# Second normalisation on GpSimd, routing two tiles at a time, and a new order of the first score maxima

## Chip, cores and metric

One Trainium2 chip, one core of it. The metric is the device time of one launch in microseconds, the median of several executions. Each profile is of one execution.

## The reference

A two-layer model over x of 2 x 2048 tokens with 256 features, all in float32:

```python
xi = layernorm(x) @ Wi.T + bi
h  = tanh(xi[t] + h @ Wh.T + bh)          # a recurrence over 2048 tokens
x1 = x + h
n  = layernorm(x1)
q, k = n @ Wq, n @ Wk                     # 8 heads of 64
gl_v, gl_o = n @ Ws, n @ Wd               # 5 experts per head
v   = sum over the 2 best experts of sigmoid(gl_v) * (n @ Wv[e])
att = softmax(q k.T / 8) v
out = x1 + sum over the 2 best experts of gl_o of att @ Wo[e]
```

## The kernel before

**Recurrence.** The 2048 steps are cut into 64 chunks of 32 per sequence that run side by side, after 16 warm-up steps each. In step s (L = 32) TensorE multiplies the states (`h_part`), ScalarE takes tanh (`step`), and VectorE copies the input part of the next step into PSUM (`seed_inputs`). From step 16 on TensorE also turns a finished row back (`back_to_rows`), VectorE adds it to x (`add_row`) and takes its statistics (`measure`, semaphore `measured`). At the end VectorE compares last with first states (`diff`, `worst`, `flag`); every engine reads the flag, and only where it is set does an If branch run the recurrence again. `cleared` is what releases the rest.

**Second normalisation.** The 32 rows have four `PARTS` of eight. `statistics` is eight linked instructions of eight columns, `deviations` is thirteen, then comes `less`. VectorE does part 0 inside its recurrence loop, at steps 26 and 28; GpSimd does parts 1 to 3 after `cleared`. ScalarE's `normalise(s)` waits for its part (`norm2_known`).

**Tile loop.** For each of 16 tiles j, TensorE transposes the normalised rows, projects keys and queries at j = 4, 8, 12 (`project`), multiplies tokens with the expert and routing weights (`token_products`, two per tile), and from j = 5 on issues score maxima between them. `FIRST[-1]` are the last keys, projected after the loop.

**Maxima.** Softmax takes off, for each query, the greatest of its scores. One `maximum(m)` is two products of 128 queries with 512 keys for the two heads into the one buffer `mx_ps`; VectorE reduces it and frees it (`mx_free`), and TensorE's maximum m waits for `mx_free >= m`. A unit u has 16 of them; 32 units of 16 steps make the main loop of 512 steps. After a unit's last maximum VectorE reduces them to a shift, and TensorE spreads it (`spread_shift`). Unit 0's 16 maxima are all ahead of the main loop, the first 12 in the tile loop. Inside the main loop each pair of steps has two, and three where the list `AHEAD` has an entry.

**Routing.** Tiles go in groups, `ROUTED`. For group n VectorE compares logits of different experts (`compare(n)`, four instructions into `above`, behind `ranked >= n`), GpSimd adds and subtracts these (`count_ranks(n)`, eight linked instructions, then `ranked`), and VectorE makes gates (`sigmoids(n)`: an addition and a reciprocal; `choose(n)`: two instructions behind `ranked >= n + 1`, then `gates_ready`). GpSimd mixes values from them: `values(t, part)`, five instructions in four parts for tiles 2t and 2t + 1. All of these are in program order on their engines, in an order written out by hand: GpSimd's is ranks 0, values 0 and 1, ranks 1, values 2, ranks 2, values 3, ranks 3, values 4 and 5, ranks 4. VectorE's compares stand ahead of maxima 0, 4, 8, 12 and behind 15.

**Main loop.** A pair of steps has on TensorE one maximum, the scores of both steps, another maximum, work beside, the rest of the maxima, and the products with the values of the two steps before. ScalarE seeds PSUM with the shift and takes exponentials; VectorE and GpSimd add them up (`add_low`, `add_high`).

Of the kernel before, what the change touches and what calls it, by code (L numbers as in the profile page):

```python
# [8 lines left out]
ALU = mybir.AluOpType  # L9
# [48 lines left out]
ROUTED = [(0, 4), (4, 8), (8, 12), (12, 15), (15, 16)]  # L58
# [91 lines left out]
def layer(nc, x, wi_t, wh_t, bi, bh, wq, wk, w_tok, wo, out):  # L150
# [5 lines left out]
    with ExitStack() as ctx:  # L156
# [103 lines left out]
        back_again, added_again, dve_again, redone, cleared = sems("back_again", "added_again", "dve_again", "redone", "cleared")  # L260

# [90 lines left out]
        with nc.Block() as block:  # L352
# [115 lines left out]
            def _(pool):  # L468
# [104 lines left out]
                pool.wait_ge(ranks_set, E)  # L573
                pool.wait_ge(cleared, 1)
                for lo, hi in PARTS[1:]:
                    pool.wait_ge(measured, hi)
                    statistics(e, norm_link, lo, hi - lo)
                    deviations(e, norm_link, lo, hi - lo)
                    norm_link(e.tensor_tensor(less[:, lo:hi], mean[:, lo:hi], rstd[:, lo:hi], ALU.mult))
                    e.tensor_scalar(less[:, lo:hi], less[:, lo:hi], -1.0, None, ALU.mult).then_inc(norm2_known, 1)  # L580
# [24 lines left out]
            def _(eng):  # L605
                v = nc.vector

                def maximum(m):
# [3 lines left out]
                    if m % UNIT == UNIT - 1:  # L612
# [95 lines left out]
                lo, hi = PARTS[0]  # L708
                for s in range(WARM, L):
# [27 lines left out]
                with eng.If(again == 1):  # L737
# [4 lines left out]
                    eng.wait_ge(h_ready, 2 * (WARM + C * L))  # L742
                    links_again = [0]
# [12 lines left out]
                    statistics(v, link_again, lo, hi - lo)  # L756
                    deviations(v, link_again, lo, hi - lo)
                    v.scalar_tensor_tensor(less[:, lo:hi], mean[:, lo:hi], -1.0, rstd[:, lo:hi], ALU.mult, ALU.mult
                                           ).then_inc(redone, 1)
# [43 lines left out]
                compare(4)  # L803
                for g in range(0, STEPS + BLOCK, BLOCK):
# [21 lines left out]
            def _(pe):  # L826
# [20 lines left out]
                def maximum(m):  # L847
# [6 lines left out]
                    if m % UNIT == 0:  # L854
# [510 lines left out]
```

## Time and profile before

| | |
|---|---|
| median of 3 runs | 1591.97 us (1591.46 to 1593.42) |
| profiled execution | 1594.88 us, its span 1592.7 us |
| TensorE products busy | 1515.7 us, 95% |
| VectorE busy | 1067.1 us, 67% |
| ScalarE busy | 1238.3 us, 78% |
| GpSimd busy | 1308.5 us, 82% |
| mean granted clock of TensorE | 0.985 of full speed |
| recurrence | to about 117 us of the span |
| tile loop | 124 to 221 us |
| main loop | from 227 us |

The span runs from the first to the last instruction on the chip, and the execution's own time is 2.2 us more. Busy shares are means over stages with different limits; the lines of the timeline give for an instruction, or several merged ones, its start and duration, and in brackets how long its engine had been idle and what released it.

### The profile page before, as it was taken

What the parts mean: (1) busy time and instruction counts of PE and PEld (TensorE: products, weight loads), DVE (VectorE), ACT (ScalarE), POOL (GpSimd) and SP (SyncE); (2) the same over time, 40 slices, a digit from 0 to 9 for tenths busy, and PEclk for the clock granted to TensorE, in tenths of its full rate; (3) what the DMA queues carried; (4) which work ended last, traced back from release to release, by engine and by line L of the source; (5) the groups of instructions that cost most, each with busy time, mean ns of one, the idle gap of its engine ahead of it and who ended that gap; (6) DMA issues with size and microseconds to landing.
All of it is one profiled execution on the core that took longest, in us unless ns stands there. A gap on an engine that the chain in (4) does not pass through costs nothing.

```text
span 1592.7 us, 23315 instructions
## 1 busy us (share of the span) xinstructions
PE 1515.7 (95%) x7505; PEld 631.4 (40%) x7505; DVE 1067.1 (67%) x1423; ACT 1238.3 (78%) x1583; POOL 1308.5 (82%) x1162
## 2 busy tenths in 40 slices
PE   6978879999999999999999999999999999999997
PEld 6964333333333333333333333333333333333433
DVE  7155657777777777777777776667666677777532
ACT  4436537788888888888888888888888888888883
POOL 1005767789999999999999998888988989998766
PEclk9988969999999999999999999999999999999999
DMA  3006220111011101111111121111211101100112
GB/s 136 1 1 184 83 63 9 32 31 30 23 40 25 25 27 37 31 30 31 37 47 47 47 69 52 52 52 44 58 52 43 34 23 30 31 15 17 30 41 60
DMA packets 79688, 68.41 MB, mean 43 GB/s; under 512 B 34832, under 2 KB 74832, under 8 KB 79056
## 3 DMA queue, kind: packets, MB, share of 16 engines
q1 hardware_dynamic: 79568, 66.94, 14.9%
q8 instruction: 60, 0.98, 0.3%
q14 instruction: 60, 0.49, 0.1%
HBM read 50.55 MB, written 16.37 MB: 42 GB/s over the span
## 4 chain that ended last, share of the span: by engine, by line
PE 68%; ACT 9%; issue 4%; DVE 2%; POOL 1%; ACTq 0%; DVEq 0%
PE av L892 27%; PE s_ps L880 18%; ACT probs L1162 9%; PE mx_ps L859 8%; PE s_ps L843 7%; PE s_ps L946 2%; PE s_ps L900 2%; PE s_ps L906 2%; PE s_ps L932 1%; POOL sum_hi L571 1%; DVE tops L611 1%; DVE sum_ps L639 1%; PE mx_ps L946 1%; POOL mixed_o L545 0%; ACT s_ps L1190 0%
## 5 line engine op out<-in xcount | busy, mean ns | idle before, releaser
L611 DVE TENSOR_REDUCE tops<-mx_ps 128x2 f32<-128x1024 f32 x512 | 625.2, 1221 | 344.6 <-PE mx_ps L859 342.0
L571 POOL TENSOR_TENSOR sum_hi<-sum_hi,probs 128x512 f32<-128x512 f32 x448 | 573.2, 1279 | 109.8 <-ACT probs L1162 96.6
L1162 ACT ACTIVATE probs<-s_ps 128x1024 f32<-128x1024 f32 x512 | 497.5, 1022 | 168.7 <-PE s_ps L880 107.0
L1190 ACT ACTIVATE s_ps<-shift_t 128x1024 f32<-128x1024 f32 x510 | 515.1, 1024 | 44.6 <-DVE y L660 21.0
L880 PE MATMUL s_ps<-q_s,k_s 64*128 64x512 f32 x2048 | 491.8, 598 | 2.7 <-ACT s_ps L1190 2.3
L892 PE MATMUL av<-probs,v_sb 128*64 128x512 f32 x2048 | 491.9, 601 | 0.0
L859 PE MATMUL mx_ps<-k_hi,q_hi 64*128 64x512 f32 x1024 | 294.8, 572 | 19.4 <-DVE tops L611 18.2
L639 DVE TENSOR_TENSOR sum_ps<-probs,sum_ps 128x512 f32<-128x512 f32 x416 | 287.2, 690 | 35.4 <-ACT probs L1162 16.1
L880 PEld LDWEIGHTS s_ps<-q_s,k_s 64*128 64x128 f32 x2048 | 180.4, 186 | 158.8 <-ACT s_ps L1190 112.3
L892 PEld LDWEIGHTS av<-probs,v_sb 128*64 128x64 f32 x2048 | 132.7, 136 | 249.9 <-issue 231.3
L859 PEld LDWEIGHTS mx_ps<-k_hi,q_hi 64*128 64x128 f32 x1024 | 96.1, 184 | 339.4 <-DVE tops L611 228.1
L515 POOL TENSOR_TENSOR mixed_v<-xv_c,gates 128x640 f32<-128x640 f32 x128 | 159.2, 1266 | 11.9 <-DVE gates L783 11.1
L545 POOL TENSOR_TENSOR mixed_o<-o_rows,chosen 128x640 f32<-128x640 f32 x128 | 158.6, 1261 | 9.3 <-ACT o_rows L1214 4.0
L295 POOL TENSOR_TENSOR sm<-st 128x8 f32<-128x8 f32 x3 | 0.6, 211 | 116.8 <-DVEq L760 115.6
L522 POOL TENSOR_TENSOR mixed_v<-mixed_v 128x512 f32<-128x512 f32 x64 | 82.9, 1296 | 0.5
L556 POOL TENSOR_TENSOR acc<-acc,mixed_o 128x640 f32<-128x640 f32 x48 | 74.5, 1552 | 0.2
L551 POOL TENSOR_TENSOR acc<-acc,mixed_o 128x640 f32<-128x640 f32 x48 | 74.1, 1545 | 0.2
L843 PE MATMUL s_ps<-xn_t,w_odd 128*64 128x512 f32 x256 | 63.6, 618 | 3.0 <-ACT probs L1162 0.4
L843 PE MATMUL s_ps<-xn_t,w_even 128*64 128x512 f32 x256 | 61.3, 604 | 2.5 <-ACT probs L1162 0.4
L1236 ACT ACTIVATE h_t<-s_ps,bias 128x128 f32 (+1 forms) x86 | 27.2, 364 | 42.5 <-PE s_ps L984 42.4
L984 PE MATMUL s_ps<-h_t,wh_sb 128*128 128x128 f32 (+1 forms) x336 | 47.5, 286 | 6.9 <-DVE s_ps L694 3.6
L528 POOL TENSOR_TENSOR v_sb<-mixed_v 128x256 f32<-128x256 f32 x64 | 50.3, 786 | 4.2
(134 smaller groups left out, 1154.8 us busy)
## 6 DMA issues: line engine op xcount, KB each, us to landing
xv_c<-xv_dram SPq DMA_DIRECT2D x64, 320.0 KB, 3.1
shift_t<-shift_dram SPq DMA_DIRECT2D x29, 512.0 KB, 5.1
xv_dram<-tok_sb SPq DMA_DIRECT2D x32, 160.0 KB, 1.8
x_sb<-x SPq DMA_DIRECT2D x4, 1024.0 KB, 7.8
x_dram<-xn SPq DMA_DIRECT2D x8, 512.0 KB, 6.9
x<-x_dram SPq DMA_DIRECT2D x32, 128.0 KB, 2.3
out<-y SPq DMA_DIRECT2D x64, 64.0 KB, 2.1
acc_dram<-acc SPq DMA_DIRECT2D x4, 640.0 KB, 3.5
```

Source lines behind the costliest of these rows:

```text
L515: linked(e.tensor_tensor(mixed_v[:, j], xv_c[t % 3][:, j].unsqueeze(1).to_broadcast([P, 2, E, DH]), gates[:, p // PAIRS, 2 * n + j, p % PA ...
L522: linked(e.tensor_tensor(m[:, :, 0:4:2, :], m[:, :, 0:4:2, :], m[:, :, 1:4:2, :], ALU.add), v_link, v_links)
L545: linked(e.tensor_tensor(mixed_o[:, j], o_rows[:, 2 * batch + j].unsqueeze(2).to_broadcast([P, 2, E, DH]), chosen[:, 2 * batch + j].unsque ...
L571: e.tensor_tensor(a, a0, x, ALU.add).then_inc(hi_added, 1)
L611: v.tensor_reduce(tops[:, u % 2, i, c, :], mx_ps[:], AX.X, ALU.max).then_inc(mx_free, 1)
L639: v.tensor_tensor(to[:], x, former, ALU.add).then_inc(lo_added, 1)
L843: ins = mm(bank_of(key)[half, :], w_pair[p % 2][:, k, 0 if what == "k" else 1, half], tokens[:, k, :], start=(k == 0), stop=(k == DC - 1))
L859: ins = mm(mx_ps[:, h, :], q_hi[u % SLOTS][HALVES[h], i * P:(i + 1) * P], k_hi[p % 2][HALVES[h], c * CH:(c + 1) * CH], start=True, stop=True)
L880: mm(s_ps[2 * pair_of(g) + h], k_s[p % 2][HALVES[h], j * P:(j + 1) * P], q_s[u % SLOTS][HALVES[h], :], start=False, stop=True, skip_group_ ...
L892: ins = mm(av[HALVES[h], :], v_sb[p % 2][:, j, h, :], probs[g % PBUF][:, h, :], start=(j == 0), stop=(j == UNIT - 1))
L1162: a(probs[g % PBUF][:], s_pair[pair_of(g)][:], ACT.Exp, scale=SCALE).then_inc(exp_done, 2)
L1190: a(s_pair[pair_of(g)][:], shift_t[u % 2][:].bitcast(F32), ACT.Copy).then_inc(seed_in, 1)
```

## The change

The chain for parts 0 and 1 of the second normalisation goes to GpSimd and ahead of its reading of the flag; it is a function `normalisers` there, and VectorE's recurrence loop has none of it. Where the flag is set, GpSimd does both parts again in an If of its own. Routing groups are one of four tiles and six of two. VectorE's compares, sigmoids and choices are put at other maxima, and GpSimd's order is ranks 0, values 0 and 1, ranks 1, ranks 2, values 2, ranks 3, values 3, ranks 4, values 4, ranks 5, values 5, ranks 6. The last keys are projected and kept inside tile 15, ahead of the last tokens. Two maxima of the second unit (u = 1) are done ahead of unit 0's last four, 18 stand ahead of the main loop, and `AHEAD` loses its entries 2 and 8.

```diff
-ROUTED = [(0, 4), (4, 8), (8, 12), (12, 15), (15, 16)]
+ROUTED = [(0, 4), (4, 6), (6, 8), (8, 10), (10, 12), (12, 14), (14, 16)]
-MAXIMA_BESIDE = [(0,), (1,), (2,), (3,), (4,), (5,), (6,), (7,), (8,), (9, 10), (11,)]
-AHEAD = (2, 8, 16, 18, 20, 22, 32, 34)
+MAXIMA_BESIDE = [(0,), (1,), (2,), (3,), (4,), (5,), (6,), (7,), (8,), (9, 10), (11, 12, 13)]
+AHEAD = (16, 18, 20, 22, 32, 34)
+EARLY = 2
 def maxima_before(g):
-    return min(UNIT + g + sum(a < g for a in AHEAD), STEPS)
+    return min(UNIT + EARLY + g + sum(a < g for a in AHEAD), STEPS)
...
         def tile_of(m):
+            if UNIT - 4 <= m < UNIT - 4 + EARLY:
+                m += 4
+            elif UNIT - 4 + EARLY <= m < UNIT + EARLY:
+                m -= EARLY
             u, n = divmod(m, UNIT)
-            return (u, n // NCH, n % NCH) if u else (u, n % 4, n // 4)
+            return (u, n // NCH, n % NCH) if u >= 2 else (u, n % 4, n // 4)
...
+                def normalisers(link, lo, hi, known):
+                    statistics(e, link, lo, hi - lo)
+                    deviations(e, link, lo, hi - lo)
+                    link(e.tensor_tensor(less[:, lo:hi], mean[:, lo:hi], rstd[:, lo:hi], ALU.mult))
+                    e.tensor_scalar(less[:, lo:hi], less[:, lo:hi], -1.0, None, ALU.mult).then_inc(known, 1)
+                for lo, hi in PARTS[0:2]:
+                    pool.wait_ge(measured, hi)
+                    normalisers(norm_link, lo, hi, norm2_known)
+                pool.wait_ge(flagged, 1)
+                again = e.value_load(flag[0:1, 0:1], min_val=0, max_val=1)
+                with pool.If(again == 1):
...
                 pool.wait_ge(cleared, 1)
-                for lo, hi in PARTS[1:]:
+                for lo, hi in PARTS[2:]:
                     pool.wait_ge(measured, hi)
...
-                for n, ts in enumerate(((0, 1), (2,), (3,), (4, 5), ())):
+                for n, ts in enumerate(((0, 1), (), (2,), (3,), (4,), (5,), ())):
...
-                    if s == WARM + 10:
-                        eng.wait_ge(measured, hi)
-                        statistics(v, link, lo, hi - lo)
-                    elif s == WARM + 12:
-                        deviations(v, link, lo, hi - lo)
-                        v.scalar_tensor_tensor(less[:, lo:hi], mean[:, lo:hi], -1.0, rstd[:, lo:hi], ALU.mult, ALU.mult
-                                               ).then_inc(norm2_known, 1)
...
-                for m in range(UNIT):
-                    if m in (4, 8):
-                        compare(m // 4)
-                    elif m == 12:
-                        compare(3)
-                        sigmoids(3)
-                        choose(2)
+                for m in range(UNIT + EARLY):
+                    if m in (2, 4, 6, 8):
+                        compare(m // 2)
+                    elif m == 11:
+                        compare(5)
                     maximum(m)
-                    if m in (0, 4, 8):
-                        sigmoids(m // 4)
-                    elif m in (2, 7):
-                        choose(m // 4)
-                compare(4)
+                    if m in (0, 2, 4, 6, 8):
+                        sigmoids(m // 2)
+                    elif m == 11:
+                        sigmoids(5)
+                    if m in (2, 4, 6, 8):
+                        choose(m // 2 - 1)
+                    elif m == 11:
+                        choose(4)
+                compare(6)
...
                     if g == 2:
-                        sigmoids(4)
-                    elif g in (4, 6):
-                        choose(g // 2 + 1)
+                        sigmoids(6)
+                        choose(5)
+                    elif g == 6:
+                        choose(6)
...
+                        if j == JT - 1:
+                            project(FIRST[-1])
+                        for m in MAXIMA_BESIDE[j - 5][0:1] if 5 <= j else ():
+                            maximum(m)
                         token_products(B * (j - 1) + 1)
-                project(FIRST[-1])
-                for b in range(B):
-                    token_products(B * (JT - 1) + b)
-                for m in range(12, UNIT):
+                        for m in MAXIMA_BESIDE[j - 5][1:2] if 5 <= j else ():
+                            maximum(m)
+                token_products(B * (JT - 1))
+                maximum(MAXIMA_BESIDE[-1][2])
+                token_products(B * (JT - 1) + 1)
+                for m in range(14, UNIT + EARLY):
                     maximum(m)
```

## Rows read from the trace of the kernel before

**Rows 1.** Page, costliest groups: line, engine, instruction, tiles, count, busy, mean ns, idle before.

```profile
L859 PE MATMUL mx_ps<-k_hi,q_hi 64*128 64x512 f32 x1024 | 294.8, 572 | 19.4 <-DVE tops L611 18.2
...
L611 DVE TENSOR_REDUCE tops<-mx_ps 128x2 f32<-128x1024 f32 x512 | 625.2, 1221 | 344.6 <-PE mx_ps L859 342.0
...
L639 DVE TENSOR_TENSOR sum_ps<-probs,sum_ps 128x512 f32<-128x512 f32 x416 | 287.2, 690 | 35.4 <-ACT probs L1162 16.1
```

**Rows 2.** Timeline, recurrence: start, us, engine, line, instruction, tiles, count, idle before.

```profile
101.95 1.13 PE L984 MATMUL s_ps<-h_t,wh_sb 128*128 128x128 f32 x8 [0.21 <-ACT h_t L1236]
...
103.51 1.13 PE L984 MATMUL s_ps<-h_t,wh_sb 128*128 128x128 f32 x8 [0.21 <-ACT h_t L1236]
...
104.01 0.16 DVE L295 TENSOR_TENSOR sm<-st 128x8 f32<-128x8 f32 x1
...
111.38 2.07 PE L984 MATMUL s_ps<-h_t,wh_sb 128*128 128x128 f32 x8 [2.32 <-DVE s_ps L694]
...
116.86 0.60 DVE L723 TENSOR_TENSOR diff<-h_t 128x126 f32<-128x126 f32 x2
```

**Rows 3.** Timeline behind the flag: GpSimd's normalisation chain and TensorE's first transpose.

```profile
121.70 0.21 POOL L295 TENSOR_TENSOR sm<-st 128x8 f32<-128x8 f32 x1 [115.61 <-DVEq L760]
...
124.10 1.09 PE L953 MATMUL av<-ident,x_sb 128*128 128x128 f32 x4 [4.10 <-issue]
...
129.22 0.21 POOL L295 TENSOR_TENSOR sm<-st 128x8 f32<-128x8 f32 x1 [0.95 <-DVE st L704]
```

**Rows 4.** Timeline of GpSimd in the tile loop: ranks and values.

```profile
147.29 5.05 POOL L491 TENSOR_TENSOR rank<-rank,above 128x512 f32<-128x512 f32 x4 [4.44 <-DVE above L770]
...
152.41 1.62 POOL L491 TENSOR_TENSOR rank<-rank,wh_sb 128x256 f32<-128x256 f32 x2
...
158.69 2.48 POOL L515 TENSOR_TENSOR mixed_v<-xv_c,gates 128x640 f32<-128x640 f32 x2 [3.45 <-DVE gates L783]
...
163.40 0.73 POOL L531 TENSOR_TENSOR v_sb<-v_sb,mixed_v 128x256 f32<-128x256 f32 x1
...
226.59 0.75 POOL L491 TENSOR_TENSOR rank<-rank,wh_sb 128x64 f32<-128x64 f32 x2
```

**Rows 5.** VectorE in routing: timeline, and groups by shape.

```profile
147.58 1.49 DVE L770 TENSOR_TENSOR wh_sb<-logit 128x256 f32<-128x256 f32 x1
...
156.56 1.23 DVE L611 TENSOR_REDUCE tops<-mx_ps 128x2 f32<-128x1024 f32 x1 [0.60 <-PE mx_ps L859]
...
L776 DVE RECIPROCAL gates<-gates 128x320 f32<-128x320 f32 x3 | 6.5, 2153 | 0.1
```

**Rows 6.** Timeline of TensorE in the tile loop, at the score maxima.

```profile
171.77 0.50 PE L859 MATMUL mx_ps<-k_hi,q_hi 64*128 64x512 f32 x2 [0.64 <-DVE tops L611]
...
175.52 0.49 PE L859 MATMUL mx_ps<-k_hi,q_hi 64*128 64x512 f32 x2
...
196.82 0.80 PE L859 MATMUL mx_ps<-k_hi,q_hi 64*128 64x512 f32 x2 [3.77 <-DVE tops L611]
...
203.44 0.49 PE L859 MATMUL mx_ps<-k_hi,q_hi 64*128 64x512 f32 x2
...
214.20 0.79 PE L859 MATMUL mx_ps<-k_hi,q_hi 64*128 64x512 f32 x2 [3.54 <-DVE tops L611]
...
220.86 1.94 PE L868 MATMUL s_ps<-ident_r,shift 128*128 128x128 f32 x8 [1.64 <-DVE shift L618]
```

**Rows 7.** Timeline of TensorE, first instructions of pairs of steps, main loop.

```profile
233.72 0.50 PE L859 MATMUL mx_ps<-k_hi,q_hi 64*128 64x512 f32 x2
...
256.10 0.50 PE L859 MATMUL mx_ps<-k_hi,q_hi 64*128 64x512 f32 x2 [2.03 <-DVE tops L611]
...
259.33 0.79 PE L859 MATMUL mx_ps<-k_hi,q_hi 64*128 64x512 f32 x2
...
264.28 0.50 PE L859 MATMUL mx_ps<-k_hi,q_hi 64*128 64x512 f32 x2
...
268.68 0.49 PE L859 MATMUL mx_ps<-k_hi,q_hi 64*128 64x512 f32 x2
```

More of the change, by code:

```diff
@@ L344, in tile_of, with last_of @@
         def tile_of(m):
+            if UNIT - 4 <= m < UNIT - 4 + EARLY:
+                m += 4
+            elif UNIT - 4 + EARLY <= m < UNIT + EARLY:
+                m -= EARLY
             u, n = divmod(m, UNIT)
-            return (u, n // NCH, n % NCH) if u else (u, n % 4, n // 4)
+            return (u, n // NCH, n % NCH) if u >= 2 else (u, n % 4, n // 4)
+        def last_of(m):
+            if m < 2 * UNIT - 1:
+                return 0 if m == UNIT + EARLY - 1 else None
+            return m // UNIT if m % UNIT == UNIT - 1 else None
         def tail_rows(f):
@@ L573, in _, with norm_link_again @@
                 pool.wait_ge(ranks_set, E)
+                def normalisers(link, lo, hi, known):
[9 more added lines that the diff above has]
+                with pool.If(again == 1):
+                    links_again = [0]
+                    def norm_link_again(ins):
+                        links_again[0] += 1
+                        ins.then_inc(norm2_again, 1)
+                        pool.wait_ge(norm2_again, links_again[0])
+                    pool.wait_ge(cleared, 1)
+                    for lo, hi in PARTS[0:2]:
+                        normalisers(norm_link_again, lo, hi, redone)
                 pool.wait_ge(cleared, 1)
-                for lo, hi in PARTS[1:]:
+                for lo, hi in PARTS[2:]:
                     pool.wait_ge(measured, hi)
[L577 to L580, printed above, removed]
+                    normalisers(norm_link, lo, hi, norm2_known)
                 pool.wait_ge(back, L)
                 e.memset(wo_sb[0:DH, 2, :], 0.0).then_inc(consts, 1)
-                for n, ts in enumerate(((0, 1), (2,), (3,), (4, 5), ())):
+                for n, ts in enumerate(((0, 1), (), (2,), (3,), (4,), (5,), ())):
                     count_ranks(n)
@@ L611, in maximum @@
                     v.tensor_reduce(tops[:, u % 2, i, c, :], mx_ps[:], AX.X, ALU.max).then_inc(mx_free, 1)
-                    if m % UNIT == UNIT - 1:
+                    if last_of(m) is not None:
                         if u >= BY_TENSOR + 2:
@@ L707, in _ @@
                 seed_inputs(WARM, WARM + WARM)
-                lo, hi = PARTS[0]
                 for s in range(WARM, L):
@@ L742, in _ @@
                     eng.wait_ge(h_ready, 2 * (WARM + C * L))
+                    eng.wait_ge(norm2_known, 2)
                     links_again = [0]
@@ L755, in _ @@
                             link_again(v.bn_stats(st[:, s, :], xn[:, s, :]))
[L756 to L759, printed above, removed]
                 eng.sem_inc(cleared, 1)
@@ L853, in maximum @@
                         pe.wait_ge(added, L)
-                    if m % UNIT == 0:
+                    if m % UNIT == 0 or m < UNIT + EARLY:
                         pe.wait_ge(kept, PROJECTIONS["q", p, u % NCH] + 1)
-                    if m % PAIR < (NCH if u else UNIT):
+                    if m % PAIR < NCH or m < UNIT + EARLY:
                         pe.wait_ge(kept, PROJECTIONS["k", p, c] + 1)
@@ L1085, in _ @@
                             back_to_rows(s)
-                        if 5 <= j:
-                            for m in MAXIMA_BESIDE[j - 5]:
-                                maximum(m)
+                        if j == JT - 1:
+                            project(FIRST[-1])
+                        for m in MAXIMA_BESIDE[j - 5][0:1] if 5 <= j else ():
+                            maximum(m)
                         token_products(B * (j - 1) + 1)
-                project(FIRST[-1])
-                for b in range(B):
-                    token_products(B * (JT - 1) + b)
-                for m in range(12, UNIT):
+                        for m in MAXIMA_BESIDE[j - 5][1:2] if 5 <= j else ():
[4 more added lines that the diff above has]
+                for m in range(14, UNIT + EARLY):
                     maximum(m)
@@ L1267, in _ @@
                             step(s % 2, r * L + (WARM + L + s), s + 1)
-                    act.wait_ge(redone, 1)
+                    act.wait_ge(redone, 2)
                 def normalise(s):
@@ L1296, in _ @@
                         tokens(B * (j - 1) + b)
+                        if b == 0 and j == JT - 1:
+                            a(ident_r[:], ident[:], ACT.Copy).then_inc(ident_copied, 1)
+                            keep(FIRST[-1])
                     for s in range(2 * j + 4, min(2 * j + 6, L)):
                         normalise(s)
-                a(ident_r[:], ident[:], ACT.Copy).then_inc(ident_copied, 1)
-                keep(FIRST[-1])
                 for b in range(B):
```

1 line of the change is left out of this document (added).

## The prediction

> **What bounds the kernel now.** I read the page first: its table of the span shows TensorE at nine tenths from the fifth slice to the last but one, at full granted clock. Its lines by cost come next: over all 512 score maxima TensorE idled 19.4 us in front of them, 18.2 of those for VectorE's reduction of the one buffer `mx_ps`, and one reduction takes 1.22 us [rows 1]. The timeline then says where those waits lie. From about 264 us two steps take 4.40 us without a wait to speak of [rows 7], so the loop runs at TensorE's own pace, and whatever moves the entry into that stretch moves the end by as much. The change acts on three places ahead of it: the recurrence (to 117 us), the tile loop with the routing (124 to 221 us), and the first ten steps of the main loop (227 to 264 us).
>
> **Part 1, normalisation off VectorE in the recurrence.** The recurrence runs at 103.51 − 101.95 = 1.56 us a step. At step 26 the eight linked instructions of `statistics` start on VectorE at 104.01, ahead of the copy that seeds the next step; at step 28 the fourteen of `deviations` and `less` follow, TensorE idles 2.32 us before 111.38 and then shows a product of 2.07 us where it was 1.13: the granted clock is at its lower level, 1.2 GHz of 2.4, after that idle time [rows 2]. Without them four more steps follow 103.51 at 1.56, so the last product starts at 109.75. The tail from a product to the vector instruction behind its row's statistics was 104.01 − 101.95 = 2.06, so `diff` starts at 111.81 instead of 116.86: 5.05 us earlier. I take −5.1, with −4.5 and −5.4 as ends (the lower clock coming in the last steps for another reason, or a shorter tail at full clock).
>
> What it adds: the same chain on GpSimd, 23 linked instructions, took 129.22 − 0.95 (idle) − 121.70 = 6.57 us for eight rows [rows 3]. Rows 0 to 7 are measured in step 24, two steps before the one that ends at 104.01, so at 100.9; the chain runs from about 101 to 107.7, beside the recurrence, and ScalarE asks for it only behind the flag (now about 113.8). Rows 8 to 15 are measured at about 113.5 and known at 120.1; ScalarE reads row 8 only two tiles later, about 131. GpSimd then reads the flag and jumps over the If; TensorE, behind its own jump over the same If, idled 4.10 us for nothing that the trace names [rows 3]. GpSimd is next needed when rows 16 to 23 are measured (129.22 − 5.1 = 124.1, which is 4.0 after 120.1), and had 4.44 us of idle time before the first ranks [rows 4], so a jump up to some 8 us costs nothing, and each us beyond it one. Cost taken: 0. One of these GpSimd instructions, 0.21 us [rows 3], could hold up a copy of the recurrence by its own length at most; the copy is out of the way before the next product, so I charge nothing, and three steps at 0.21 would be 0.6, the end of −4.5. All later times below are **in the clock of the trace before**; the 5.1 us come off at the end.
>
> **Part 2, routing in twos.** This is where I see a new wait. `compare(n)` overwrites `above` and waits for `ranked >= n`, so `compare(2)` waits for `count_ranks(1)`. Before, `compare(2)` stood at maximum 8. Now it stands ahead of maximum 4, while GpSimd still does values 0 and 1 ahead of `count_ranks(1)`.
> - VectorE before maximum 2 now does `compare(1)`: 640 columns. A two-input VectorE add of 512 columns takes 0.69 [rows 1], so the four instructions take about 1.05 beside an idle GpSimd. After it `sigmoids(1)` comes ahead of `choose(0)`: a reciprocal of 320 columns took 2.15, so 160 take 1.08, with its addition 1.4 [rows 5]. 0.60 of it falls into idle time that VectorE had there [rows 5]: `choose(0)` ends 1.9 late, and values 0 start at 160.6 instead of 158.69.
> - Values 0 took 163.40 + 0.73 − 158.69 = 5.44; twice that is 10.9 and some gaps: 171.6. Ranks of two tiles: pairs with 256, 192, 128 and 64 columns, 1.62 + 1.33 + 1.04 + 0.75 = 4.74 (the middle two on a line between the measured ones), with gaps 5.0. `count_ranks(1)` ends at 176.6 [rows 4].
> - `compare(2)` from 176.75: its first two instructions 0.65, its last two beside `count_ranks(2)`. Beside 512-column GpSimd instructions such a one of 256 columns took 1.49 [rows 5]. With GpSimd instructions of 0.8 I take 0.9 each, in all 2.45 (ends: 1.05 unblocked, 3.6 at the row's price). Maximum 4 is reduced by 180.4.
> - TensorE wants to issue maximum 5 at 171.1 (in the trace 171.77, after 0.64 of waiting) and gets the buffer at 180.5. A tile takes 175.52 − 171.77 = 3.75. In the trace a wait of 3.77 before 196.82 was followed by maxima of 0.80 instead of 0.49, and the tile's work of 3.75 took until 203.44: 6.62, so 2.9 lost at the lower level [rows 6]. After 9.4 us of idle I charge the same 2.9: maximum 6 at 180.5 + 3.75 + 2.9 = 187.1, 11.6 later than 175.52.
>
> In the Trainium skill, "SBUF — State Buffer", section on the engine ports, the pair of ports that VectorE and GpSimd share is an exclusive lock, taken by a vector instruction with two SBUF inputs against a GpSimd one that reads SBUF, and the loser blocks for a whole instruction. By that each late compare here waits up to one 0.8 us instruction and then runs; `compare(2)` would take 2.6. With shared bandwidth instead it would stay near 1.05, and the sum would be 1.4 us better. The row of 1.49 agrees with the lock.
>
> From there on nothing waits long. Maximum 7 is at 194.6 (a tile and two projections of 1.9 each), 8 at 198.4, 9 at 202.1, 10 at 204.0, 11 at 208.3 (keys now ahead of it), 12 at 210.2. Each later compare finds its ranks: 3 at 182.6 for 185, 4 at 194.4 for 196.7, 5 at 205.5 for 205.8, GpSimd being busy back to back. The old wait of 3.77 us at maximum 10, the 2.9 of slow clock behind it [rows 6] and a shorter wait before it are gone, because a four-tile `compare` no longer stands there. VectorE's `sigmoids(5)` and `choose(4)` after maximum 11 hold maximum 13 to 213.5 (1.4 of waiting); it was 214.20 before, with 3.54 of waiting.
>
> **Part 3, two maxima of unit 2 and last keys in front.** These are the second unit's first two (index u = 1), put ahead of unit 0's last four, so TensorE and VectorE work on them while the last keys are projected and kept; the two edits have one answer with part 2. Maxima 14 to 17 then go through the single buffer at 1.22 for the reduction and 0.6 for product and handover, 1.8 each, 2.1 at the lower clock (three took 6.3 from 214.20 to the shift's reduction before 220.86): the last is reduced at about 223.1, and `spread_shift(0)` starts at 223.3 instead of 220.86 [rows 6]. So parts 2 and 3 make this stretch **2.4 us longer**; ends 0.5 (unblocked compare, less slow clock) and 5.0 (every compare at the row's price, 2.1 for each of the four).
>
> **Part 4, first steps of the main loop.** Steps 2 and 8 had three maxima; now every pair has two, and the three-tile `choose(3)` at step 4 goes. From step 2 (233.72) to step 10 (259.33) the loop took 25.6 us, with a wait of 2.03 at 256.10 and the lower clock after it [rows 7]. In the new order VectorE ends the reductions at about 245.9, 250.5 and 255.7, holding TensorE 0.4 to 0.6 us a pair (its own need is 4 x 4.40 and a projection of 1.9, 19.5 in all), and step 10 comes 22.1 us after step 2. The pair at 259.33 took 4.95 for 4.40, 0.55 more. Sum 3.5 + 0.55: −4.0. Ends: −0.5 (`sigmoids(6)`, `choose(5)`, `choose(6)` blocked by GpSimd, the slow clock returns) and −6.6 (TensorE's own pace). Its cover until `choose(6)`: `count_ranks(6)` ends about 229, and step 6 is about 246. `compare(6)` lies beside the spread. Before `spread_shift(0)` TensorE is as idle as before, so the slow stretch behind it is left as it was.
>
> **Sum.** −5.1 + 2.4 − 4.0 = −6.7. The profiled execution took 1594.88 (span 1592.7, the rest around it), so it would take 1588.2. The median of the runs is 2.9 lower, 1591.97, and moves by the same: **1585.3**. A change under 0.2%, 3.2 us, can't be told from none here.
>
> **Rivals.**
> A, the wait of `compare(2)` does not bite (GpSimd ahead of my count). For it: 2-tile ranks are not in the trace. Against: values 0 and 1 alone are 10.9 us. Then GpSimd's chain is the floor: 160.6 with four values ahead of `compare(5)` (21.8), four `count_ranks` (19.8) and gaps ends at 202.6 against my 205.5, and behind it maximum 11 is reduced at 205, not 210. Sum −6.7 − 4.9 = −11.6: 1580.4.
> B, the main loop gives nothing back. VectorE still has 0.7 x 2 + 1.22 x 2 = 3.8 us a pair, of 4.4, and a blocked instruction of 256 columns ran to 1.49 [rows 5], so three such can fill a pair. With −0.5 for part 4 and 3.6 for part 2: −2.0, 1590.0.
> C, slower: the long wait at maximum 5 leaves TensorE at its lower clock for longer than one tile. Against it: full clock was back 6.6 us after 196.82; for it: the idle time is two and a half times as long. If it stays through maximum 8, 14.9 us of work cost 14.9 instead of 2.9; 1.4 is absorbed at maximum 13: +10.6, sum +3.9, 1595.9. It decides from some 11 us of work at half rate on.
> D, GpSimd's jump takes over 8 us: at 12 us, ranks, values and with them maximum 5 come 4 later, sum −2.7. I count it with C.
>
> **Chances.** Forecast 0.62 (its own range 1581.5 to 1588.8), A 0.13, B 0.15, C and D 0.10. Faster: 0.62 + 0.13 and a little of B, 0.77; same: 0.15; slower: 0.08 (part of C and D lands in the band). For 8 in 10 I take 1579.5 to 1590.5, which holds the forecast, A's value and B's value; C is left out.
>
> **What would show it.** Step 1: no VectorE `sm` rows between 90 and 117, product starts 1.56 apart to the end, `diff` near 111.8; GpSimd's first `sm` near 101. Step 2: one long wait for maximum 5, near 166 in the new clock, some 9 us, with VectorE idle ahead of a `compare` that GpSimd's `rank` releases, no long waits at maxima 9 and 10, `spread_shift` near 218.2. Step 4: step 10 starts 22 us after step 2, no wait of 2 us. The forecast is wrong if that wait is absent (A), if slow products go on past maximum 6 (C), or if the pairs at steps 4 to 8 still take over 5 us (B).

## The result, and the profile after

In its first comparison the changed kernel took 1588.61 us (median of 9 runs, 1586.05 to 1589.33) against 1591.64 for the kernel before (9 runs): ratio 0.9973, interval 0.9965 to 0.9982, which is 4.3 us faster (2.9 to 5.6). In a second comparison, `after_again` below, the ratio was 0.9963 (0.9950 to 0.9976), 5.9 us. The profiled execution took 1589.12 us with a span of 1587.2 us, against 1594.88 and 1592.7: 5.5 us less of span. The forecast was 1585.3, 6.7 us less, in a range of 1579.5 to 1590.5. The measured median lies in the range, some 3 us above the forecast. Ratios and intervals are of fast runs: one run of `after_again` (2477 us, mean granted clock 0.568) and one of the kernel before beside it (1746 us, 0.844) are not in them.

The page's costliest groups, for the lines that answer to [rows 1] (columns as there; the line numbers are the changed kernel's):

```profile
L884 PE MATMUL mx_ps<-k_hi,q_hi 64*128 64x512 f32 x1024 | 294.8, 572 | 19.8 <-DVE tops L644 18.6
...
L644 DVE TENSOR_REDUCE tops<-mx_ps 128x2 f32<-128x1024 f32 x512 | 625.1, 1221 | 324.6 <-PE mx_ps L884 322.0
```

In all, TensorE idles as long as before for the reductions: 18.6 us for 18.2. So nothing is gained from that total; what matters is where the waits lie, and what the clock does behind them.

**Recurrence.** The timeline from step 25 on, with GpSimd beside it (start, duration, engine, line, instruction, count, idle before); it answers to [rows 2, 3]:

```profile
101.39 0.21 POOL L298 TENSOR_TENSOR sm<-st 128x8 f32<-128x8 f32 x1 [95.30 <-DVE st L737]
...
102.21 1.13 PE L1009 MATMUL s_ps<-h_t,wh_sb 128*128 128x128 f32 x8 [0.21 <-ACT h_t L1264]
...
103.77 1.13 PE L1009 MATMUL s_ps<-h_t,wh_sb 128*128 128x128 f32 x8 [0.21 <-ACT h_t L1264]
...
110.01 1.13 PE L1009 MATMUL s_ps<-h_t,wh_sb 128*128 128x128 f32 x8 [0.21 <-ACT h_t L1264]
...
112.07 0.60 DVE L748 TENSOR_TENSOR diff<-h_t 128x126 f32<-128x126 f32 x2
...
113.86 0.21 POOL L298 TENSOR_TENSOR sm<-st 128x8 f32<-128x8 f32 x1 [5.94 <-DVE st L737]
...
119.50 1.08 PE L978 MATMUL av<-ident,x_sb 128*128 128x128 f32 x4 [4.36 <-issue]
...
125.18 0.21 POOL L298 TENSOR_TENSOR sm<-st 128x8 f32<-128x8 f32 x1 [4.81 <-DVE st L737]
```

The product at 102.21 is the one that was at 101.95. Products stay 1.56 us apart up to the last, at 110.01, and at full clock (1.13 us each). From that product to `diff` it is 112.07 − 102.21 = 9.86 us, before 116.86 − 101.95 = 14.91: 5.05 us are gone, as forecast. GpSimd works on its first chain from 101.39, and TensorE's products are not held up by it. Its wait of 4.81 us before 125.18 ends with VectorE's statistics of row 23, so the jump over the If cost nothing.

Between `diff` and maximum 0 the forecast had no term. Here are the two stretches from the first transpose to maximum 0, the kernel before first, each with its length, the busy time and count of PE, PEld (TensorE's weight loads), DVE, ACT and POOL, TensorE's granted clock (1.00 is full speed), and the DMA's share and GB/s:

```profile
124.10:147.50 23.40, 23.24 (x102) 13.89 (x102) 9.63 (x27) 15.22 (x49) 12.96 (x63) 0.92 0.90 233
...
119.50:143.70 24.20, 24.03 (x100) 14.70 (x100) 9.70 (x27) 15.19 (x49) 10.48 (x51) 0.89 0.87 224
```

The stretch is 0.8 us longer, and the mean granted clock in it lower. With the 0.2 us more between `diff` and the first transpose, maximum 0 follows `diff` by 31.64 us where it was 30.63: 1.0 us of the recurrence's gain is lost here.

**Tile loop.** The new wait, where the forecast put it. GpSimd's values 0 and ranks 1, VectorE's `compare(2)`, TensorE's maxima 0, 4, 5 and 6, and maximum 0 of the kernel before at the end [rows 4 to 6]:

```profile
156.69 2.47 POOL L529 TENSOR_TENSOR mixed_v<-xv_c,gates 128x640 f32<-128x640 f32 x2 [5.23 <-DVE gates L805]
...
167.64 2.81 POOL L505 TENSOR_TENSOR rank<-rank,above 128x256 f32<-128x256 f32 x4
...
171.64 0.78 POOL L505 TENSOR_TENSOR rank<-rank,above 128x64 f32<-128x64 f32 x2
...
172.57 0.69 DVE L792 TENSOR_TENSOR above<-logit 128x256 f32<-128x256 f32 x2 [11.02 <-POOLq L509]
...
173.18 0.80 DVE L792 TENSOR_TENSOR wh_sb<-logit 128x128 f32<-128x128 f32 x1
...
143.71 0.50 PE L884 MATMUL mx_ps<-k_hi,q_hi 64*128 64x512 f32 x2
...
163.53 0.50 PE L884 MATMUL mx_ps<-k_hi,q_hi 64*128 64x512 f32 x2
...
175.35 0.80 PE L884 MATMUL mx_ps<-k_hi,q_hi 64*128 64x512 f32 x2 [7.99 <-DVE tops L644]
...
181.07 0.50 PE L884 MATMUL mx_ps<-k_hi,q_hi 64*128 64x512 f32 x2
```

```profile
147.49 0.50 PE L859 MATMUL mx_ps<-k_hi,q_hi 64*128 64x512 f32 x2
```

VectorE idles 11.02 us ahead of `compare(2)`, released by GpSimd at the end of ranks 1 (171.64 + 0.78 = 172.42). TensorE idles 7.99 us ahead of maximum 5 and then works at the lower clock: the product takes 0.80, and a tile of 3.75 us takes 181.07 − 175.35 = 5.72. The granted clock fell to its lower level at about 172.7, while TensorE still waited, and was full again at 179.5.

**End of the tile loop** (`compare(5)`, then maxima 9, 13, 16, and the spread of the first shift) [rows 6]:

```profile
200.53 2.06 DVE L792 TENSOR_TENSOR above<-logit 128x256 f32<-128x256 f32 x2
...
202.51 1.40 DVE L792 TENSOR_TENSOR wh_sb<-logit 128x128 f32<-128x128 f32 x1
...
196.11 0.50 PE L884 MATMUL mx_ps<-k_hi,q_hi 64*128 64x512 f32 x2
...
208.98 0.50 PE L884 MATMUL mx_ps<-k_hi,q_hi 64*128 64x512 f32 x2 [1.65 <-DVE tops L644]
...
215.85 0.80 PE L884 MATMUL mx_ps<-k_hi,q_hi 64*128 64x512 f32 x2 [1.32 <-DVE tops L644]
...
220.40 1.94 PE L893 MATMUL s_ps<-ident_r,shift 128*128 128x128 f32 x8 [1.64 <-DVE shift L651]
```

The wait of 3.77 us at maximum 10 is gone, and so is one of 1.93 us at maximum 9 in the timeline before. `compare(5)` takes 3.6 us; it falls beside two 640-column instructions of GpSimd and the 512-column one behind them. The last four maxima are a chain of reduction, handover and product at the lower clock, 2.1 us each. The spread is at 220.40, where the forecast's sign was 218.2: the gain of the recurrence has almost gone by then.

**Main loop**, up to step 14, with TensorE's projection in steps 0 and 1 first [rows 7]:

```profile
229.79 2.37 PE L868 MATMUL s_ps<-xn_t,w_odd 128*64 128x512 f32 x8
...
232.09 0.50 PE L884 MATMUL mx_ps<-k_hi,q_hi 64*128 64x512 f32 x2
...
251.42 0.50 PE L884 MATMUL mx_ps<-k_hi,q_hi 64*128 64x512 f32 x2 [1.06 <-DVE tops L644]
...
253.95 0.50 PE L884 MATMUL mx_ps<-k_hi,q_hi 64*128 64x512 f32 x2 [0.16 <-DVE tops L644]
...
262.65 0.50 PE L884 MATMUL mx_ps<-k_hi,q_hi 64*128 64x512 f32 x2
```

Step 2 is at 232.09, step 10 at 253.95 and step 14 at 262.65. The largest wait is 1.06 us, not 2.03, and the clock does not fall behind it. The projection took 2.37 us where the kernel before has it in its timeline with

```profile
230.26 3.53 PE L843 MATMUL s_ps<-xn_t,w_odd 128*64 128x512 f32 x8
```

because the full clock came back earlier: at 230.7, which is 10.3 us after the spread, for 233.5 and 12.6 us before.

### The profile page after: what moved, and what is told of

It is laid out like the page before. It is cut to its first block, busy times and chain, and to the rows that moved or that the text cites. A ratio compares the mean times of both kernels' runs of the same rounds, so it can differ in the third digit from the quotient of the medians.

```text
span 1587.2 us, 23365 instructions
## 1 busy us (share of the span) xinstructions
PE 1511.8 (95%) x7505; PEld 628.9 (40%) x7505; DVE 1070.7 (67%) x1417; ACT 1237.8 (78%) x1583; POOL 1314.5 (83%) x1201
## 4 chain that ended last, share of the span: by engine, by line
PE 69%; ACT 10%; issue 4%; DVE 2%; POOL 1%; ACTq 0%; DVEq 0%
PE av L917 27%; PE s_ps L905 19%; ACT probs L1190 9%; PE mx_ps L884 8%; PE s_ps L868 7%; PE s_ps L971 2%; PE s_ps L925 2%; PE s_ps L931 2%; PE s_ps L957 1%; PE mx_ps L971 1%; DVE tops L644 1%; DVE sum_ps L672 1%; POOL sum_hi L585 1%; ACT s_ps L1218 0%; POOL mixed_o L559 0%
## 5 line engine op out<-in xcount | busy, mean ns | idle before, releaser
L884 PE MATMUL mx_ps<-k_hi,q_hi 64*128 64x512 f32 x1024 | 294.8, 572 | 19.8 <-DVE tops L644 18.6
L585 POOL TENSOR_TENSOR sum_hi<-probs 128x512 f32<-128x512 f32 x32 | 45.7, 1429 | 7.8 <-ACT probs L1190 7.8
```

What stands on the lines that cost most here:

```text
L585: e.tensor_tensor(a, a0, x, ALU.add).then_inc(hi_added, 1)
L884: ins = mm(mx_ps[:, h, :], q_hi[u % SLOTS][HALVES[h], i * P:(i + 1) * P], k_hi[p % 2][HALVES[h], c * CH:(c + 1) * CH], start=True, stop=True)
```

## Experiments

All are timed against the kernel before, in three comparisons. The traces reach the recurrence at different times: its first product starts between 20.7 and 21.0 us in five of them and between 22.5 and 23.0 in the other seven, ahead of everything that was edited. Whether that goes with the kernel or with the execution is open; the two kernels traced twice had the same start both times, within 0.5 us. So I read two stretches inside each trace, which carry no such difference: from maximum 0 to the spread of the first shift, and from the spread to the first maximum of step 14. Each is a difference of two starts in TensorE's timeline.

| kernel | ratio to before (95%) | maximum 0 to spread, us | spread to step 14, us |
|---|---|---|---|
| before | 1 | 220.86 − 147.49 = 73.37 | 268.68 − 220.86 = 47.82 |
| changed | 0.9973 (0.9965 to 0.9982) | 220.40 − 143.71 = 76.69 | 262.65 − 220.40 = 42.25 |
| after_again | 0.9963 (0.9950 to 0.9976) | 219.63 − 142.89 = 76.74 | 261.79 − 219.63 = 42.16 |
| norm_only | 0.9971 (0.9959 to 0.9983) | 213.94 − 141.76 = 72.18 | 261.47 − 213.94 = 47.53 |
| no_norm | 0.9989 (0.9980 to 0.9998) | 222.16 − 145.58 = 76.58 | 264.41 − 222.16 = 42.25 |
| ranks_first | 0.9923 (0.9910 to 0.9936) | 213.69 − 143.51 = 70.18 | 255.88 − 213.69 = 42.19 |
| no_early | 0.9977 (0.9968 to 0.9986) | 215.57 − 143.12 = 72.45 | 263.33 − 215.57 = 47.76 |
| old_routing | 0.9981 (0.9972 to 0.9990) | 220.98 − 143.00 = 77.98 | 265.45 − 220.98 = 44.47 |
| keys_back | 0.9963 (0.9949 to 0.9978) | 217.05 − 141.38 = 75.67 | 259.97 − 217.05 = 42.92 |
| interleaved | 0.9914 (0.9899 to 0.9929) | 208.94 − 143.13 = 65.81 | 251.44 − 208.94 = 42.50 |
| late_choice | 0.9896 (0.9881 to 0.9911) | 205.74 − 141.64 = 64.10 | 249.32 − 205.74 = 43.58 |
| late_again | 0.9889 (0.9872 to 0.9906) | 205.85 − 141.78 = 64.07 | 249.41 − 205.85 = 43.56 |

Two traces of one kernel (changed and after_again, late_choice and late_again) agree within 0.1 us in both stretches. `after_again` is the changed kernel and `late_again` is late_choice, each in another comparison.

### norm_only: part 1 alone

```diff
 (the kernel before; GpSimd first, then VectorE's recurrence loop)
+                for lo, hi in PARTS[0:2]:
+                    pool.wait_ge(measured, hi)
+                    normalisers(norm_link, lo, hi, norm2_known)
...
-                for lo, hi in PARTS[1:]:
+                for lo, hi in PARTS[2:]:
...
-                    if s == WARM + 10:
-                        eng.wait_ge(measured, hi)
-                        statistics(v, link, lo, hi - lo)
...
```

> The kernel before with part 1 alone: parts 0 and 1 of the second normalisation on GpSimd, ahead of the flag; routing, maxima and keys as before. My theory (the recurrence gives 5.05 us at `diff`, and about 1 us of it is lost again while TensorE's granted clock stays low for longer behind the flag) expects -3.8 to -4.5 us against before, ratio 0.9972 to 0.9976, and `diff` near 112. The rival, that the gain of the whole change comes from the main loop and the recurrence's share is hidden by something later, expects within 1 us of before.

Measured: 1588.54 us, ratio 0.9971, 4.6 us faster (2.7 to 6.5). `diff` in its timeline:

```profile
109.94 0.60 DVE L735 TENSOR_TENSOR diff<-h_t 128x126 f32<-128x126 f32 x2
```

It is at 109.94, 2.1 earlier than in the changed kernel's trace with the same code, and so is the first product of the recurrence (20.83 for 22.97): the difference lies ahead of the recurrence and is not the change's. From that product to `diff` it is 89.11 us here, 89.10 in the changed kernel and 94.15 in the kernel before. The gain of the recurrence reaches the end, a little above the 3.8 to 4.5 that I expected, and the rival is out. This kernel too loses time behind the flag (`diff` to maximum 0 is 31.82 us for 30.63), and it is 1.2 us shorter between maximum 0 and the spread.

### no_norm: part 1 undone

```diff
 (the changed kernel)
-                for lo, hi in PARTS[0:2]:
-                    pool.wait_ge(measured, hi)
-                    normalisers(norm_link, lo, hi, norm2_known)
...
+                    if s == WARM + 10:            # VectorE does part 0 again
+                        eng.wait_ge(measured, hi)
+                        statistics(v, link, lo, hi - lo)
...
```

> The changed kernel with part 1 undone: VectorE does part 0 inside the recurrence again. My theory (routing in twos costs 3.3 us up to the spread of the first shift, the main loop gives 5.6 back, some 0.5 is lost later) expects -1.0 to -2.5 us against before. The rival that the whole gain is the recurrence's expects 0 to +1 us; the rival that the parts don't add up, since the tile loop is paced by GpSimd and eats what is gained ahead of it, expects nearly the same time as the changed kernel, -3 to -5.

Measured: ratio 0.9989, 1.8 us faster than before (0.3 to 3.2). The stretches are the changed kernel's, 76.58 and 42.25. The two halves add up: 4.6 + 1.8 = 6.4, against 4.3 and 5.9 for both together. So all of routing, early maxima and keys together bring 1.8 us: 3.2 lost ahead of the spread and 5.6 won behind it. Counted from the first product of the recurrence the spread comes 3.8 us later than in the changed kernel (201.20 for 197.43), so the tile loop does not eat what is gained ahead of it. From that product to `diff` this trace has 93.54 us, 0.6 less than the kernel before with the same code: the granted clock was full again at 113.0, where before it stayed low past `diff`. Against this trace part 1 is worth 4.4 us there, against the kernel before 5.05.

### after_again: the changed kernel, second comparison

> The changed kernel as it is, in the same comparison as the three others: -3 to -4.5 us against before, 1.8 to 3.3 us apart between its runs; a second trace shows whether the wait of 8 us at maximum 5 and the length of the slow clock behind the flag are the same from one execution to the next.

Measured: 1588.0 us, ratio 0.9963, 5.9 us faster (3.8 to 8.0), more than the 3 to 4.5 that I expected. TensorE's wait at maximum 5 is there again, within 0.03 us:

```profile
174.55 0.80 PE L884 MATMUL mx_ps<-k_hi,q_hi 64*128 64x512 f32 x2 [8.02 <-DVE tops L644]
```

From TensorE's first transpose to maximum 0 it was 24.21 us in the changed kernel, 24.04 here, 24.83 in norm_only, 24.08 in no_norm, and 23.39 in the kernel before. no_norm has the old recurrence and is no shorter than the others, so the slow clock behind the flag does not follow from part 1, as I had assumed before these runs. The granted clock stayed at its lower level for 3.6 us from the first transpose in the kernel before, and for 5.1 to 6.6 us in these four. The kernel before has one trace, so whether this goes with the kernels or with the executions is open.

### ranks_first: the disputed wait taken away

```diff
-                for n, ts in enumerate(((0, 1), (), (2,), (3,), (4,), (5,), ())):
+                for n, ts in enumerate(((), (0, 1), (2,), (3,), (4,), (5,), ())):
```

> The changed kernel with one edit on GpSimd: `count_ranks(1)` ahead of values 0 and 1, in the idle time in which GpSimd waits for the first gates. If the wait of `compare(2)` for these ranks is what holds TensorE for 8 us at maximum 5, that wait goes, and the tile loop is next held by later compares that wait for GpSimd: the spread of the first shift 5 to 7 us earlier, time -9 to -11 us against before, 5 to 7 below the changed kernel. If the time in front of the main loop is set by GpSimd's total work or VectorE's and not by that wait, the spread moves by less than 2 us and the time stays within 2 us of the changed kernel.

Measured: 1582.04 us, ratio 0.9923, 12.3 us faster than before (10.2 to 14.3); a little more than my theory's 9 to 11. Ranks 1 now lie in GpSimd's idle time ahead of the first gates. VectorE's compares 3 and 4, TensorE's maxima 5, 9 and 10, and the spread:

```profile
174.10 1.76 DVE L792 TENSOR_TENSOR above<-logit 128x256 f32<-128x256 f32 x2 [4.41 <-POOLq L509]
...
184.97 1.76 DVE L792 TENSOR_TENSOR above<-logit 128x256 f32<-128x256 f32 x2 [2.93 <-POOLq L509]
...
167.07 0.49 PE L884 MATMUL mx_ps<-k_hi,q_hi 64*128 64x512 f32 x2
...
189.37 0.52 PE L884 MATMUL mx_ps<-k_hi,q_hi 64*128 64x512 f32 x2 [3.30 <-DVE tops L644]
...
192.96 0.56 PE L884 MATMUL mx_ps<-k_hi,q_hi 64*128 64x512 f32 x2
...
213.69 1.94 PE L893 MATMUL s_ps<-ident_r,shift 128*128 128x128 f32 x8 [1.64 <-DVE shift L651]
```

Maximum 5 at 167.07 has no wait, and no lower clock behind it. The spread comes 6.5 us earlier after maximum 0. Now GpSimd releases two later compares, after 4.41 and 2.93 us of VectorE's idle time, and TensorE waits 3.30 at maximum 9. The granted clock falls right behind that maximum (lower level from 189.7 to 193.1), and the work up to maximum 10 takes 3.59 us, where in the changed kernel it takes 2.04 and a wait of 0.69. GpSimd, busy back to back, now sets the pace, as in rival A, which had 11.6 us.

### no_early: the two early maxima undone

```diff
-AHEAD = (16, 18, 20, 22, 32, 34)
+AHEAD = (2, 8, 16, 18, 20, 22, 32, 34)
-EARLY = 2
+EARLY = 0
```

> The changed kernel with 16 maxima ahead of the main loop and three at steps 2 and 8 again; routing, keys and normalisation as changed. The main loop's part was 5.6 us between the shift's spread and step 14 (47.8 before, 42.2 changed). If that comes from the two maxima, it goes back to 46 to 47.8 here, while the spread comes 3 to 4.2 us earlier (two turns of the one buffer at 2.1), so the time is 0 to +2 us against the changed kernel, -4 to -2 against before. If it comes from `choose(3)` of three tiles leaving step 4, the stretch stays near 43 to 44 and the time is 2 to 3 us below the changed kernel.

Measured: ratio 0.9977. The wait at the third maximum of step 8 is back, 2.03 us and a product at the lower clock:

```profile
215.57 1.94 PE L893 MATMUL s_ps<-ident_r,shift 128*128 128x128 f32 x8 [1.64 <-DVE shift L651]
...
250.85 0.80 PE L884 MATMUL mx_ps<-k_hi,q_hi 64*128 64x512 f32 x2 [2.03 <-DVE tops L644]
...
263.33 0.50 PE L884 MATMUL mx_ps<-k_hi,q_hi 64*128 64x512 f32 x2
```

The main loop's stretch goes from 42.25 to 47.76, so without the two maxima all 5.5 us are lost, although the three-tile choice at step 4 is gone here too. Ahead of the spread they cost 76.69 − 72.45 = 4.24, two turns of the buffer at 2.1. Their net is 1.3 us.

### old_routing: the five old groups

```diff
-ROUTED = [(0, 4), (4, 6), (6, 8), (8, 10), (10, 12), (12, 14), (14, 16)]
+ROUTED = [(0, 4), (4, 8), (8, 12), (12, 15), (15, 16)]
-                for n, ts in enumerate(((0, 1), (), (2,), (3,), (4,), (5,), ())):
+                for n, ts in enumerate(((0, 1), (2,), (3,), (4, 5), ())):
...
-                    if m in (2, 4, 6, 8):
+                    if m in (4, 8):
...
-                        sigmoids(6)
-                        choose(5)
...
```

> The changed kernel with the five old routing groups and their old places; normalisation, early maxima and keys as changed. If routing in twos costs what its wait at maximum 5 costs (8.0 us and 2.0 of slow clock) and gives back the waits of 1.9 and 3.8 and 2.9 of slow clock at maxima 9 and 10, it costs some 1 to 2 us net up to the spread: this one reaches it 0.5 to 2 us earlier, and the main loop loses 0 to 1.5 by `choose(3)`: within 2 us of the changed kernel. If the routing groups are what brings the change its gain, it is 3 us or more slower than the changed kernel.

Measured: 1590.18 us, ratio 0.9981. By medians that is 1.6 to 2.2 us slower than the changed kernel in other comparisons, by the stretches 1.29 + 2.22 = 3.5. My expectation was wrong on its first half: this one does not reach the spread earlier, but 1.3 us later. TensorE's maxima 10 and 13, spread, and step 14:

```profile
192.32 0.80 PE L881 MATMUL mx_ps<-k_hi,q_hi 64*128 64x512 f32 x2 [1.34 <-DVE tops L644]
...
208.96 0.80 PE L881 MATMUL mx_ps<-k_hi,q_hi 64*128 64x512 f32 x2 [6.72 <-DVE tops L644]
...
220.98 1.94 PE L890 MATMUL s_ps<-ident_r,shift 128*128 128x128 f32 x8 [1.63 <-DVE shift L651]
...
265.45 0.50 PE L881 MATMUL mx_ps<-k_hi,q_hi 64*128 64x512 f32 x2
```

I had not priced the `compare(3)`, `sigmoids(3)` and `choose(2)` of three and four tiles that stand between maxima 11 and 12: with the maxima packed there, TensorE waits 6.72 us at maximum 13. So with the maxima in their new places routing in twos is worth 1.3 us ahead of the spread, although it brings the wait of 8 us, and 2.2 us behind it. Behind the spread the two edits lean on each other. With neither the stretch is 47.82 (47.53 in norm_only), with routing in twos alone (no_early) 47.76, with the early maxima alone (old_routing) 44.47, with both 42.25: the early maxima bring 3.1 to 3.4 us by themselves, and routing in twos adds its 2.2 only beside them. My second rival, a difference of 3 us or more, is met by the stretches and not by the medians, so that question stays open.

### keys_back: last keys behind tile 15's tokens again

```diff
-                        if j == JT - 1:
-                            project(FIRST[-1])
...
+                project(FIRST[-1])
                 token_products(B * (JT - 1))
```

> The changed kernel with the last keys projected and kept behind tile 15's tokens again. The maxima that need these keys are 14 to 17, and 12 and 13 stand between, so by my reading the place of the projection moves nothing by more than 0.5 us (two projections' time, 1.9 us, is the bound): the same time as the changed kernel, -3 to -6 against before. If the earlier keys carry a part of the gain of their own, this one is 1 to 2 us slower, and maximum 14 waits for `kept`.

Measured: ratio 0.9963, as after_again. The stretches are 1.02 us shorter and 0.67 us longer, more than the 0.5 that I expected of either, but 0.35 together, and maximum 14 does not wait. Both intervals are some 2 us wide on either side, so the place of the keys brings nothing that can be measured.

### interleaved and late_choice: the remaining waits

```diff
 (interleaved: GpSimd's order, and the load of values 4)
-                for n, ts in enumerate(((0, 1), (), (2,), (3,), (4,), (5,), ())):
+                for n, ts in enumerate(((), (0,), (1,), (2,), (3,), (4,), (5,))):
-                    for t in {5: (0, 1), 6: (2,), 9: (3,), 10: (4,), 14: (5,)}.get(j, ()):
+                    for t in {5: (0, 1), 6: (2,), 9: (3,), 12: (4,), 14: (5,)}.get(j, ()):
 (late_choice: these two leave the place between maxima 11 and 12)
-                    elif m == 11:
-                        sigmoids(5)
...
-                    elif m == 11:
-                        choose(4)
+                sigmoids(5)
+                choose(4)
                 compare(6)
```

> The changed kernel with GpSimd's order ranks 0, 1, values 0, ranks 2, values 1, ranks 3, values 2, ranks 4, values 3, ranks 5, values 4, ranks 6, values 5, and the load of values 4 on the DMA queue two tiles later. With ranks 1 alone moved, VectorE still idled 4.4 and 2.9 us ahead of compares that wait for ranks, and TensorE 3.3 at maximum 9. If those waits pace the loop, they go: spread of the first shift 2 to 4 us earlier than with ranks 1 alone, -13 to -15 us against before. If the last maxima's turns of the one buffer and VectorE's instructions set the pace by then, it is within 1.5 us of it.

> The interleaved order, and `sigmoids(5)` and `choose(4)` on VectorE behind the last maximum of 18 and not between maxima 11 and 12. They take 2.6 us there (205.14 to 207.8 in the changed kernel) in front of a reduction that TensorE waits for. If the last maxima are a serial chain of VectorE and the one buffer, the spread is 1.5 to 2.6 us earlier than in the interleaved kernel, -14.5 to -17.5 against before; if values 5, now later on GpSimd, hold the first steps of the main loop, it gains nothing.

Measured: interleaved 1577.93 us, ratio 0.9914, 13.7 us faster; late_choice 1575.42 us, ratio 0.9896, 16.6 us faster (14.2 to 19.0). The spread, one of the last maxima, and step 14 of late_choice:

```profile
199.60 0.50 PE L882 MATMUL mx_ps<-k_hi,q_hi 64*128 64x512 f32 x2 [1.32 <-DVE tops L644]
...
205.74 1.94 PE L891 MATMUL s_ps<-ident_r,shift 128*128 128x128 f32 x8 [1.63 <-DVE shift L651]
...
249.32 0.51 PE L882 MATMUL mx_ps<-k_hi,q_hi 64*128 64x512 f32 x2
```

Interleaving takes 4.4 us more out of the tile loop: no VectorE wait for ranks is left there. Late choice takes 1.7 more, and loses 1.1 of it in the first steps of the main loop; the net 0.6 is all that the stretches show of the 2.5 us between the medians, whose intervals overlap, and its trace also starts the recurrence 1.8 us earlier (20.92 for 22.70). What remains at the end of the tile loop is the chain of the last maxima, with TensorE idle 1.32 us at each. A repetition:

> The interleaved order with late choice once more, in another comparison: 0.988 to 0.991 of before. If its 0.9896 was a lucky set of executions, the ratio is above 0.992.

Measured: 1575.20 us, ratio 0.9889 (0.9872 to 0.9906). late_choice beats both kernels, the changed one by 11 to 13 us.

## Why the prediction was right, and where its sizes were off

**Part 1** was right: 5.05 us at `diff`, and norm_only shows 4.6 us at the end. GpSimd's jump and its chains were hidden, as put. That it fits to the hundredth is luck, as the old recurrence itself took 94.15 us in one trace and 93.54 in another. What it left out is the way from `diff` to maximum 0, put at nothing: it took 1.0 us longer.

**Part 2, the wait.** Its place, its cause and its releaser were right, and ranks_first shows the cause: with ranks 1 moved it is gone. Its size was 7.99 us for 9.4. Of the 1.4 between them 0.9 is `compare(2)`, which took 1.59 us (172.57 to 174.16 with its last instruction's end) and not 2.45: I had taken 0.9 for each of its last two instructions, and the third took 0.80 but the fourth 0.26. Another 0.4 is `count_ranks(1)`, which ended 28.7 us after maximum 0 for 29.1. The lower clock cost 1.97 for 2.9. It lasted as long as in the row that I had priced it from (172.7 to 179.5 here, 196.0 to 202.8 before), but 2.7 us of it fell into TensorE's wait, for 0.9 there. Against maximum 0, maximum 6 came 9.3 us later than before (37.36 for 28.03); the forecast was 11.6.

**Parts 2 and 3, the tail.** This is the term that was too small. From maximum 9 to the spread the forecast has 223.3 − 202.1 = 21.2 us; measured were 220.40 − 196.11 = 24.3. `compare(5)` took 3.6 us, and the last four maxima went at 2.1 us each, not 1.8, in spite of the note that I wrote for the lower clock. The two errors, 2.3 too much at maximum 6 and 3.1 too little here, in part offset: +3.3 us for the stretch instead of +2.4, inside its ends of 0.5 and 5.0.

The rule of the Trainium skill ("SBUF — State Buffer", "Who interferes with whom") that I weighed is that a vector instruction with two SBUF inputs and a GpSimd instruction that reads SBUF exclude one another for a whole instruction. The rows agree where an instruction was blocked, and say what it costs: up to the length of the other instruction. In the trace of ranks_first a compare of 64 columns takes this long beside GpSimd's 640-column values,

```profile
163.70 1.34 DVE L792 TENSOR_TENSOR above<-logit 128x64 f32<-128x64 f32 x1
```

and 0.27 with GpSimd idle (152.92 in the changed kernel). All six of 64 columns in the changed kernel took 0.26 to 0.28, though GpSimd was at work beside five of them; beside three of these it was GpSimd's 256-column instruction that took longer, 0.87 to 0.89 us for 0.72. So a busy neighbour need not make VectorE wait, and in this kernel the fourth instruction of a compare should not have been charged one.

**Part 4** was too small by 1.6: −5.6 for −4.0. From step 2 to step 10 it was 21.86 us for 22.1 forecast; the gain behind step 10 was 0.65 for 0.55. The rest is 1.17 us between the spread and step 2: I had said that the slow stretch behind the spread stays as it was, and the full clock came back 2.3 us earlier. In norm_only, with the old maxima, the way from spread to step 2 is also 0.3 shorter, and in no_early 0.7, so not all of it belongs to this part.

**Sum.** By the marks of the two traces:

| stretch | forecast, us | traces, us |
|---|---|---|
| ahead of the recurrence's first product | 0 | +0.26 |
| recurrence, to `diff` | −5.1 | −5.05 |
| `diff` to maximum 0 | 0 | +1.01 |
| maximum 0 to spread | +2.4 | +3.32 |
| spread to step 14 | −4.0 | −5.57 |
| from step 14 on | 0 | +0.53 |
| together | −6.7 | −5.5 |

The last term (1324.55 for 1324.02 us) is within what other kernels with the same code there show, 1323.9 to 1324.8. Ahead of the main loop the forecast was 2.2 us too hopeful, and its sign for the spread, 218.2, was missed by that much; 1.6 us came back in the main loop. So the mechanisms were right, but that the sum is only 1.2 us off is in part luck. The comparisons' −4.3 and −5.9 lie on both sides of the traces' −5.5, and both intervals hold it (2.9 to 5.6 and 3.8 to 8.0).

**Rivals.** A did not come in the changed kernel. What A puts behind the wait, GpSimd's chain as the floor, came in ranks_first, within 0.7 us (12.3 for 11.6). It is a floor of that order only: interleaved has the same work on GpSimd and reaches the spread 4.4 us sooner. B did not come: `choose(6)` took 2.3 us behind step 6, and TensorE waited 1.06 us for the reduction behind it, but the clock held. C did not come: full clock was back at maximum 6.

## What to carry to other kernels

When work is cut into smaller groups that share one buffer, look for what the buffer's next user waits for in the other engine's program order: here the ranks stood behind 11 us of values that nothing was waiting for, and one edit of the order was worth more than the whole change. Work put ahead of a saturated loop costs its own chain there and gives back what it unblocks in the loop, so its net is small (1.3 us of 5.5). Two edits can need each other, so undo them one at a time and together. Measure such edits by stretches between two marks inside a trace, since the starts of the traces differ by more than the edit.

## What the runs showed of the hardware

The same wait came out within 0.04 us in five executions of four kernels (7.99, 8.02, 8.00, 8.03, 7.99), while the first product of the recurrence started at 20.7 to 21.0 us in some traces and at 22.5 to 23.0 in others.

An idle time of 8.0 us on TensorE left it at the lower of its two clock levels, 1.2 GHz, for one tile, which cost 2.0 us. One of 3.77 us before maximum 10 in the kernel before cost 2.9 [rows 6]: the shorter wait cost more, since less of the time at the lower level had passed when work began again. One of 3.30 us before maximum 9 in ranks_first is followed by a product of 0.52 us, at full clock, and the clock falls just behind it, so the first product behind a wait does not show what the wait costs; the time of the whole tile does.
